# Decoder layer on 8 cores: late query-weight blocks and edge tables placed elsewhere in the SyncE DMA queue

## What was changed

Blocks 16 to 19 are issued right behind the constants, ahead of the way out of k0 and q0. Blocks 20 and 21 follow the way back of k0 and q0, ahead of q1's way out, and the two edge tables stand behind k1's way out with no late block between. For blocks 16 to 21 the wait asks only for the eight blocks of group one, whose staging slots they take; before it asked for 11 to 16 finished blocks. Blocks 22 and 23 keep their place and their wait.

```diff
             def load_w(n):
                 if n >= 2 * KT:
-                    sp.wait_ge(w_lo, max(KT, n - W_LATE_RING + 1))
+                    sp.wait_ge(w_lo, n - W_LATE_RING + 1 if n >= 2 * KT + W_LATE_RING else KT)
...
             sp.dma_start(ident32[:, :], d["ident32"]).then_inc(const_in, 16)
+            for n in range(2 * KT, 2 * KT + 4):
+                load_w(n)
             for r in range(2):
                 send_out(r)
-            load_w(2 * KT)
             for r in range(2):
                 send_in(r)
-            for n in range(2 * KT + 1, 2 * KT + 3):
+            for n in range(2 * KT + 4, W_LOADS - 2):
                 load_w(n)
             send_out(2)
-            load_w(2 * KT + 3)
             send_in(2)
             send_out(3)
-            for n in range(2 * KT + 4, W_LOADS - 2):
-                load_w(n)
             for s in range(2):
                 sp.dma_start(edge_diag[s]..., d["edge0"]).then_inc(edge_in, 16)
             send_in(3)
```

## The program it belongs to

```python
q, k, v = x @ wq.T, x @ wk.T, x @ wv.T                # 512 tokens, 1024 wide, 32 query heads, 8 key heads
q, k = rope(q), rope(k)
s = q @ k.T / sqrt(32), causal
keep = top 8 chunks of 16 keys by chunk maximum | first 128 keys | last 128 keys
x = layernorm(x + softmax(where(keep, s, NEG)) @ v @ wo.T)
gate, up, down = (w - z) * s                          # 4-bit values, groups of 128
x = layernorm(x + (silu(x @ gate) * (x @ up)) @ down)
```

## Where the time went without the edit

| what | value |
|---|---|
| median of 3 runs | 324.49 us (322.64 to 325.63) |
| the profiled execution's own time | 323.38 us |
| its span, slowest core (core 6) | 321.5 us |
| spans of all cores | 315.3 to 321.5 us |
| PE, DVE, ACT, POOL busy | 293.9, 251.8, 222.7, 151.6 us |
| hardware DMA queue q1 | 16960 packets, 27.84 MB |
| late blocks (`w_in<-w_late`), issue to landing | 5.7 us median, 8 issues |
| edge tables (`edge_diag<-edge`), issue to landing | 6.9 us, 2 issues |
| chain of waits: PE, DMA, DVE | 46%, 32%, 8% of the span |

### Profiler output for the unedited kernel

The page is one execution under the profiler, slowest core; times in us unless marked ns, Lnnn a source line. Parts: engine busy times, 40 slices in busy tenths (PEclk is TensorE's granted clock), DMA queues, the critical chain, the costliest instruction groups (busy, mean ns, idle before and its releaser), DMA issues.

```text
span 321.5 us, 7176 instructions; the slowest of 8 cores (315.3 to 321.5 us)
## 1 busy us (share of the span) xinstructions
PE 293.9 (91%) x2728; PEld 227.2 (71%) x2728; DVE 251.8 (78%) x535; ACT 222.7 (69%) x500; POOL 151.6 (47%) x162
## 2 busy tenths in 40 slices
PE   5688498999997998998999999999999999999990
PEld 2344386867774655454888888888888888888880
DVE  2779277869999997927787887888788878888885
ACT  4643226355568886224599898989898888898992
POOL 4012604246546354204805956756656565657323
PEclk9999899999999999999999999999999999999997
DMA  7995785514564585899999999999999999600003
GB/s 184 315 317 142 204 193 144 114 34 160 164 206 128 111 176 99 169 219 196 200 185 198 196 172 193 193 199 170 210 188 189 203 182 196 137 2 2 1 2 131
DMA packets 19442, 51.63 MB, mean 161 GB/s; under 512 B 2328, under 2 KB 10136, under 8 KB 17560
## 3 DMA queue, kind: packets, MB, share of 16 engines
q0 software_dynamic: 2016, 22.02, 39.0%
q1 hardware_dynamic: 16960, 27.84, 31.8%
q10 hardware_dynamic: 432, 1.31, 1.2%
HBM read 70.27 MB, written 2.91 MB: 228 GB/s over the span
## 4 chain that ended last, share of the span: by engine, by line
PE 46%; DMA 32%; DVE 8%; POOL 5%; SPq 3%; issue 2%; ACT 2%; POOLq 0%; DVEq 0%; ACTq 0%
DMA w_space<-w 14%; DMA x_space<-w 13%; PE bank L945 13%; PE bank L1204 11%; PE bank L1219 9%; PE bank L1051 4%; DMA slot_space<-w_second 3%; PE bank L1006 2%; PE bank L1032 2%; DMA q_stack<-q_turned 2%; PE bank L1008 1%; DVE chunk_max L1313 1%; SPq L529 1%; SPq L522 1%; DMA k_turned<-rope_stage 1%
## 5 line engine op out<-in xcount | busy, mean ns | idle before, releaser
L906 ACT ACTIVATE bank<-bank,scales_in_sbuf 128x256 f32<-128x256 f32 x318 | 129.2, 444 | 16.5 <-PE bank L1204 5.2
L1490 DVE TENSOR_TENSOR bank<-bank,scales_in_sbuf 128x512 f32<-128x512 f32 x173 | 120.0, 698 | 26.4 <-PE bank L1204 20.2
L1204 PE MATMUL bank<-q_stack,w_space 128*128 128x256 f16 x384 | 53.0, 272 | 0.8 <-DMA w_space<-w 0.8
L1204 PE MATMUL bank<-q_stack,x_space 128*128 128x256 f16 x384 | 52.9, 273 | 0.4 <-DMA x_space<-w 0.3
L945 PE MATMUL bank<-x_space,w_space 128*128 128x256 f16 (+1 forms) x240 | 37.9, 294 | 6.5 <-DVE w_space L1272 6.1
L1204 PEld LDWEIGHTS bank<-q_stack,w_space 128*128 128x128 f16 x384 | 37.1, 98 | 6.0 <-issue 1.3
L1204 PEld LDWEIGHTS bank<-q_stack,x_space 128*128 128x128 f16 x384 | 37.0, 98 | 5.7 <-issue 0.6
L747 POOL CAST rope_stage<-k_stack 128x256 f16<-128x256 f32 x28 | 11.1, 395 | 59.8 <-PE bank L1219 42.2
L853 ACT ACTIVATE x_space<-bank 128x512 f32<-128x512 f32 (+2 forms) x48 | 24.7, 525 | 17.5 <-PE bank L1035 11.5
L945 PEld LDWEIGHTS bank<-x_space,w_space 128*128 128x128 f16 x240 | 22.1, 97 | 20.5 <-DVE x_space L1278 6.0
L1219 PE MATMUL bank<-rope_stage,w_space 128*128 128x256 f16 x192 | 27.7, 272 | 0.0
(11 more groups left out here) (132 smaller groups left out, 489.6 us busy)
## 6 DMA issues: line engine op xcount, KB each, us to landing
w_space<-w POOLq DMA_DIRECT2D x6, 1536.0 KB, 21.8
x_space<-w POOLq DMA_DIRECT2D x6, 1536.0 KB, 25.4
w_in<-z_rows SPq DMA_DIRECT2D x14, 512.0 KB, 28.1
w_in<-woT SPq DMA_DIRECT2D x8, 512.0 KB, 6.4
slot_space<-w POOLq DMA_DIRECT2D x2, 1536.0 KB, 18.0
w_in<-w_late SPq DMA_DIRECT2D x8, 320.0 KB, 5.7
x_space<-xT SPq DMA_DIRECT2D x8, 256.0 KB, 6.7
w_in<-w_first SPq DMA_DIRECT2D x8, 192.0 KB, 6.6
```

Source lines behind the costliest of these rows:

```text
L906: last = nc.scalar.activation(part, part, ACT.Copy, scale=by[:, half:half + 1])
L1204: last = nc.tensor.matmul(halves[chain(i)][:, half, :], weights(i)[:, half * HID + g * P:half * HID + (g + 1) * P], x1s[a][:, g, :], start ...
L1490: nc.vector.tensor_tensor(halves[b], halves[b], over_tokens(by), ALU.mult).then_inc(dve_took, 1)
```

## Measured

The edit cost 1.1% of the run time.

| | before | changed |
|---|---|---|
| median of 13 runs each | 323.86 us | 327.72 us |
| the profiled execution's own time | 323.38 us | 325.56 us |
| span of its slowest core | 321.5 us (core 6) | 323.7 us (core 5) |
| mean span of its eight cores | 318.25 us | 321.35 us |

The ratio is 1.0112, with a 95% interval of 1.0086 to 1.0139: the change costs about 3.6 us (0.0112 x 323.86). The changed kernel's median holds three disturbed runs of 345 to 373 us, which the ratio leaves out; the median of its other ten is 326.29 us.

A forecast was written before the change was run, and what follows sets the result against it. Bound by the first rotated tiles' way, k0 out then q0 back: about 2 us of blocks ahead, less 0.9 us, starts scores about 1 us later. 324.5 + 1 = 325.5 us, less slack 325.2 us, range 322.9 to 327.4.

The forecast's parts named there:

- Nobody waits for the late blocks, so issuing them early saves nothing.: At ScalarE's conversion of blocks 17 to 19, no idle time before it: earlier blocks and edge tables themselves save nothing.
- About 2 us of the blocks are still ahead of k0 when it leaves.: In the DMA queues at k0's way out: of 3.8 us for blocks 16 to 19, about 2 us remain ahead.
- may overlap with the thin traffic: DMA before k0 leaves at 26.14 us: about 1 us more of the blocks' 3.8 us absorbed, beyond 0.7 us of free shares.
- One late block no longer stands ahead of the tiles' way back, which gives 0.9 us.: Block 16, issued between the ways out and back, no longer precedes k0's way back: 320 KB, 0.9 us gained.
- The clock is at 0.58 after the wait already, so a longer wait changes little.: PE at the first scores: clock already 0.58 after the idle stretch, so a slightly longer one should change little.
- What follows is a chain of computation and moves along.: After the scores start: the rest shifts with PE's start, about 1 us later, less a little slack behind the scores.
- The forecast of 325.2 us: Whole kernel: 324.5 + 1 = 325.5 us, less a little slack; chance 0.76 for within 1%.
- The way to slower that it named, 328.3 us: k0 and q0 both wait for all 3.8 us, nothing given back; slower by over 1% had chance 0.14.

## Review

### Why the prediction was wrong

The main cause of the loss (ratio 1.0112, about 3.6 us): four late weight blocks of 320 KB, issued ahead of the rotated k0 and q0 tiles, delayed the way of these tiles to DRAM, on which the first scores wait. k0's way out grew from 2.76 to 6.05 us (means of eight cores), and the longer wait put TensorE at half clock for a part of the scores on all eight cores, where it had been three. With no block ahead the loss was gone (1.0011 of before), with two it was 1.0023. With the four blocks ahead, and PE kept busy by 22 useless matmuls during the wait, it was 1.0047.

- "Nobody waits for the late blocks, so issuing them early saves nothing." Right for the blocks that moved. ScalarE converted blocks 17 to 19 without idle time before and after the change, and moving the edge tables and blocks 20 and 21 alone measured 0.9992 of before. The block that ScalarE did wait for, before the change (1.26 us on core 1), is one of the last two, which kept their place.
- "About 2 us of the blocks are still ahead of k0 when it leaves." Mis-sized: it measured +3.3 us. The prediction took 3.8 us for the bytes, 0.7 us off for idle DMA time, and then another 1 us that "may overlap with the thin traffic". The first two give 3.1 us, close to what was measured. The third had no row behind it, and did not show up: the DMA engines' share, 1.09 from 22 to 26 us and 1.01 from there to 30 us, shows them fully occupied. The Trainium skill, page "DMA: Bandwidth & Descriptors", section "Queues, rings and completion order", says that each DMA engine takes its descriptors in ring order; the traces agree, with about 0.8 us of delay for each block put ahead (2.92, 4.56 and 6.05 us with none, two and four).
- "One late block no longer stands ahead of the tiles' way back, which gives 0.9 us." Right in size: the ways back became 1.1 us shorter, from 6.74 to 5.62 us. That it was this block's doing is not shown: with it moved in the same way and no block ahead of the way out, they became only 0.5 us shorter (6.29 us). Net, the scores started 2.2 us later after k0's way out, not 1.
- "The clock is at 0.58 after the wait already, so a longer wait changes little." This is the step that failed in kind. It was read from core 6, the slowest, on which PE had idled 4.18 us. Only three of eight cores had a fallen clock before, and the other five took 11.68 to 11.69 us for the first group's scores at full clock. After the change PE idled 3.2 to 5.3 us ahead of them, the clock fell on all eight, and they took 13.28 to 14.62 us: +1.5 us in the mean. Even the slowest core paid more, 14.35 against 13.34 us. With the 22 useless matmuls in the wait, all cores stayed at full clock and took 11.68 us, and the changed kernel's ratio fell from 1.0112 to 1.0047. The Trainium skill, page "TensorE: Matmul & The Clock Gate", section "What's actually happening", says that a gate sets the clock by how busy the engine has been recently; by that rule the 22 matmuls keep it up, and the trace agrees, with a clock of 1.00 on all cores.
- "What follows is a chain of computation and moves along." Right: the steps from the third group on are equal within 0.1 us, and the mean span grew by 3.1 us, against 3.0 us gathered by the second group.
- The forecast of 325.2 us came from a late start of 1 us; 2.2 us of late start and 1.5 us of clock stand in its place, less 0.3 us at the next group. The way to slower that it named, 328.3 us, had nearly the right size by luck: it took all 3.8 us of the blocks with nothing given back, and no clock.

### What to carry to other kernels

Data that nobody waits for shouldn't be queued ahead of a transfer that the next stage waits for, even if the DMA engines look half empty there: price it at its full bytes over the full rate, and take off idle share only where a row shows it. Ask next what the lengthened wait does to TensorE's clock, and read that from every core, since the slowest one may be the one that has paid already. If a wait can't be shortened, useless matmuls in it can pay for themselves: here 22 of them won back about 2.1 of the 3.6 us, and 14, too few for the wait on half of the cores, left them at half clock for a time.

### What the runs showed of the hardware

- The same stretch of score and projection matmuls, from the first score tile to the first bias transposes, took 11.68 us at full clock (2.4 GHz), 13.3 us with a short spell at half clock (1.2 GHz), and up to 14.7 us with a longer one (14.68 us on core 1 with two blocks ahead). In the kernel before, five cores took 11.68 to 11.69 us and three 13.34 to 13.35 us, with nothing between; in the changed kernel the eight lie from 13.28 to 14.62 us.
- The length of the last wait alone did not tell which cores fell: before the change core 0 idled 3.02 us and kept its clock, core 4 idled 2.41 us and lost it.
- A core that reaches the first bias transposes early doesn't keep all of it. The step to the second took 14.33 us at the least, and 14.6 to 15.1 us on the three cores that had been earliest before. On core 1 of these, ScalarE waited 1.26 us for the first of the last two blocks, which the change left in place.
